# Layer 0's node-only work inside the ranking loops of two edge sorts, and the last stage's ranks beside its token network

### Which function is being tuned?

```python
xn = _layernorm(x, axis=-1)
x = x + _L0_gnn_ref(xn, edge_index, ...) + _L0_mix_ref(xn[None], ...)[0]      # layer 0
x = x + _L0_ffn_ref(_layernorm(x)[None], ..., L0_ffn_edge_index)[0]           # its own 65536 edges
...
def _L3_ffn_ref(x, attention_mask, wr, br, w1, b1, w2, b2):                   # the last stage
    weights = (jnp.einsum('bsd,do->bso', x, wr) + br)[..., 0]
    k = max(1, int(CAPACITY * s))
    kk = k - 1 if k > 1 else 1
    _, idx = jax.lax.top_k(weights, k)
    sel_idx = idx[:, :kk]
    sel = jnp.take_along_axis(x, sel_idx[:, :, None], axis=1)
    h = jax.nn.gelu(jnp.einsum('bkd,dh->bkh', sel, w1) + b1)
    y = jnp.einsum('bkh,hd->bkd', h, w2) + b2
    w_sel = jnp.take_along_axis(weights, sel_idx, axis=1)
    y = y * w_sel[..., None]
    processed = jnp.zeros_like(x).at[batch_idx, sel_idx].set(y)
    return processed + x
```

### What was edited?

Two objects, `DenseStart` and `DenseMix`, hold steps that `sort_edges` calls once per group on each engine's queue (`beside.tensor(pe, i)` and so on). `DenseStart` runs beside the first sort: a node tile enters every third group and passes through norm, transposes, K and V, the table's keys and values, Q, the grouped norms and the Gram step in about ten groups; table and query rows go to DRAM tile by tile. `DenseMix` runs beside the second sort, one tile a group: transpose, product with P2, add to X; then X is stored (`parked`). Q comes back by one load ahead of `edge_rows`, and both move in front of `layer0_graph`. The clearing of the DRAM buffers moves from the start into group 2 of the second loop. In the last stage the ranking becomes a hook of `perceptron`, with four y banks in place of two, and the gates are applied in a closing block.

```diff
-def sort_edges(nc, edge, src, dst, attr, E, const, name, inv_deg=None):
+def sort_edges(nc, edge, src, dst, attr, E, const, name, beside, inv_deg=None, clear=None):
...
                         sp.dma_start(key_row[:, i % 3, :, :].rearrange("p c e -> p (c e)"), ...).then_inc(came[i % 3], 16)
+                        beside.sync(sp, i)
+                        if clear is not None and i == 2:
+                            sp.wait_ge(cleaned, 1)
+                            for to in clear[1]:
+                                rows = to.shape[0] // 128
+                                sp.dma_start(to.rearrange("(p a) w -> p a w", p=128), clean[:, 0:rows, :]).then_inc(clear[2], 16)
+                    beside.sync_end(sp)
...
                         act.copy(table[:, i % 2, :, :], S_ps[0:T, :, :]).then_inc(copied, 1)
+                        beside.scalar(act, i)
...
                         ins.then_inc(looked, 1)
+                        beside.tensor(pe, i)
                         count(pe, i).then_inc(updated, 1)
...
                             pick(i - 1)
+                        beside.vector(dve, i)
...
+class DenseStart:
+    FIRST, EPS = 4, 1e-5
+    LAST = 3 * T + FIRST
...
+    def sync(self, sp, i):
...
+        if i == 2:
...
+                sp.dma_start(to, I[of].rearrange(rows, p=128)).then_inc(self.loaded, 16)
...
+        t = self.turn(i, self.FIRST + 6)
+        if t is not None:
+            sp.wait_ge(self.t_kept, t + 1)
+            sp.dma_start(self.table[t * NP:(t + 1) * NP, :], self.out[0:NP, t % 2, :]).then_inc(self.stored[t % 2], 16)
+        t = self.turn(i, self.FIRST + 7)
+        if t is not None:
+            sp.wait_ge(self.j_kept, t + 2)
+            sp.dma_start(self.queries[t * NP:(t + 1) * NP, :], self.q_out[0:NP, t % 2, :]).then_inc(self.q_stored[t % 2], 16)
...
+    def tensor(self, pe, i):
...
+        t = self.turn(i, self.FIRST + 1)
+        if t is not None:
+            pe.wait_ge(self.j_kept, t + 1)
+            for q in range(2):
+                ins = pe.matmul(a[0:NP, :], self.xT[:, t % 2, q, 0:NP], self.wk[:, q, :], start=(q == 0), stop=(q == 1))
+            ins.then_inc(self.m_made, 1)
...
+    def scalar(self, act, i):
...
+        t = self.turn(i, self.FIRST + 2)
+        if t is not None:
+            act.wait_ge(self.m_made, t + 1)
+            if t >= 3:
+                act.wait_ge(self.grammed, t - 2)
+            act.copy(self.kv[0:NP, t % 3, :], a[0:NP, :]).then_inc(self.m_kept, 1)
...
+    def vector(self, dve, i):
...
+        t = self.turn(i, self.FIRST + 3)
+        if t is not None:
+            dve.wait_ge(self.m_kept, t + 1)
+            for g in range(8):
+                dve.bn_stats(self.stats_k[0:NP, g, :], self.kv[0:NP, t % 3, g * 64:(g + 1) * 64])
...
+        t = self.turn(i, self.FIRST + 8)
+        if t is not None:
+            dve.wait_ge(self.applied, t + 1)
+            for n, op in ((0, ALU.mult), (1, ALU.add)):
+                for half in range(2):
+                    at = self.kv[0:NP, t % 3, half * D:(half + 1) * D].rearrange("p (h c) -> p h c", h=4)
+                    ins = dve.tensor_tensor(at, at, self.rows[0:NP, 2 * half + n, :].unsqueeze(1).to_broadcast([NP, 4, 64]), op)
...
+class DenseMix:
...
+        if i == T + 8:
+            sp.wait_ge(self.added, T)
+            sp.dma_start(table_rows(self.start.parked), self.X[0:NP, :, :]).then_inc(self.start.x_parked, 16)
...
+    def vector(self, dve, i):
+        t = i - 6
+        if 0 <= t < T:
+            dve.wait_ge(self.kept, t + 2)
+            dve.tensor_tensor(self.X[0:NP, t, :], self.X[0:NP, t, :], self.out[0:NP, t % 2, :], ALU.add).then_inc(self.added, 1)
...
-def layer0_graph(nc, I, X, inv_deg, edge, const):
+def layer0_graph(nc, I, X, start, edge, const):
...
-        tile_norm(nc, X, A, "a_norm")
...
-                project(nc, halves(XT), I["L0_mix_wkT"], D, put_rows(K), "am_k", loads=loads)
-                project(nc, halves(XT), I["L0_mix_wvT"], D, put_rows(V), "am_v")
...
-                gram(nc, V, K, VK, "am_g")
...
-                project(nc, halves(XT), None, D, put_rows(X, add=X), "am_x", bias=I["L0_mix_bo"], weights_sb=P2)
-            project(nc, halves(XT), I["L0_gnn_Wq"], D, put_rows(Q), "a_q")
...
-                project(nc, halves(XT), I["L0_gnn_Wkv"], 2 * D, put_rows(KV), "a_kv")
...
@@ perceptron
+                if aside is not None:
+                    sp.dma_start(aside[0], aside[1]).then_inc(aside_loaded, 16)
...
                         for t in TILES[c]:
                             n = s * T + t
+                            if aside is not None:
+                                aside[2](dve, t)
+                                dve.wait_ge(y_made, n + 1)
+                                dve.tensor_tensor(y[0:NP, t, :], y_bank[n % YB][0:NP, 0:D], b_last[s][0:NP, :], ALU.add).then_inc(y_free, 1)
+                                continue
...
@@ layer3_tokens
+            experts(nc, XT, [(I["L3_ffn_w1"], I["L3_ffn_b1"]), (I["L3_ffn_w2"], I["L3_ffn_b2"])], 1, ACT.Gelu_apprx_tanh, Y, "h_mlp",
+                    aside=(every[0:NP, :], along(stored_w.rearrange("n a -> (n a)"), NP), rank))
...
+                    dve.scalar_tensor_tensor(out=X[0:NP, t, :], in0=Y[0:NP, t, :], scalar=gates[0:NP, t, :], in1=X[0:NP, t, :], op0=ALU.mult, op1=ALU.add)
+            on_vector(nc, "h_close", close)
-            on_vector(nc, "h_rank", rank, loads=[(every[0:NP, :], along(stored_w.rearrange("n a -> (n a)"), NP))])
-        experts(nc, XT, ..., 1, ACT.Gelu_apprx_tanh, X, "h_mlp", gates=gates)
...
@@ program
+            start = DenseStart(nc, j, I, X, const)
+            sort_edges(nc, main, I["src"], I["dst"], I["edge_attr_2"], E_MAIN, const, "em", start, inv_deg)
...
+            sort_edges(nc, gat, I["gat_src"], I["gat_dst"], None, E_GAT, const, "eg", DenseMix(start), clear=(share, spans, cleared))
+            start.load_queries(j)
+            edge_rows(nc, main, const, "mr")
+            layer0_graph(nc, I, X, start, main, const)
```

305 lines of the change are left out of this document (246 added, 59 removed).

### What did one profiled run look like?

The page is one execution under the profiler, slowest core; times in us unless marked ns, Lnnn a source line. Parts: engine busy times, 40 slices in busy tenths (PEclk is TensorE's granted clock), DMA queues, the critical chain, the costliest instruction groups (busy, mean ns, idle before and its releaser), DMA issues. The chain is left out here.

```text
span 13550.6 us, 109178 instructions
## 1 busy us (share of the span) xinstructions
PE 7491.2 (55%) x30838; PEld 5941.3 (44%) x30838; DVE 6206.9 (46%) x16506; ACT 1753.3 (13%) x4332; POOL 6051.1 (45%) x6195
## 2 busy tenths in 40 slices
PE   3433434257666445576677663545575936666535
PEld 2333333235554345554466532333454735545423
DVE  5555655448887422222122144666531134444454
ACT  0000000001111111111022111111111201111001
POOL 0666466126665066612666505666401036666000
PEclk9999999877777655588788786777787967777767
DMA  1111111036667011101333601222503323337000
GB/s 63 55 54 53 37 52 54 11 112 184 184 183 148 21 8 8 8 16 53 93 91 91 80 7 42 47 47 48 33 7 104 105 63 95 95 95 87 16 8 16
DMA packets 446700, 872.06 MB, mean 64 GB/s; under 512 B 172091, under 2 KB 258477, under 8 KB 445363
## 3 DMA queue, kind: packets, MB, share of 16 engines
q0 software_dynamic: 277568, 621.62, 21.3%
q1 hardware_dynamic: 168554, 243.62, 5.6%
HBM read 811.93 MB, written 52.88 MB: 64 GB/s over the span
## 5 line engine op out<-in xcount | busy, mean ns | idle before, releaser
L552 POOL DMA_INDIRECT ee_rows<-e_table,net_mr_data x1000 | 1005.2, 1005 | 958.4 <-POOLq L1659 468.1
L552 POOL DMA_INDIRECT ge_rows<-g_table,net_mr_data x1000 | 965.3, 965 | 647.4 <-issue 286.1
L858 POOL DMA_INDIRECT ce_rows<-c_table,net_mr_data x1000 | 947.8, 948 | 499.4 <-issue 233.5
L387 POOL DMA_INDIRECT main_slots<-em_load,em_where x784 | 804.4, 1026 | 642.6 <-DVE em_where L362 394.5
L552 POOL DMA_INDIRECT ae_rows<-a_table,net_mr_data x752 | 734.1, 976 | 525.9 <-issue 218.3
L589 PE MATMUL ee_part_ps<-ee_message,net_eye 125*125 125x256 f32 x2000 | 572.7, 450 | 603.5 <-ACT ee_part L658 372.2
L552 POOL DMA_INDIRECT be_rows<-b_table,b_br_data x728 | 699.5, 961 | 420.1 <-issue 208.4
L346 PE MATMUL em_look_ps<-em_table,em_hot_tT 25*128 25x125 f32 x1568 | 366.9, 421 | 721.0 <-issue 607.0
L589 PEld LDWEIGHTS ee_part_ps<-ee_message,net_eye 125*125 125x125 f32 x2000 | 450.2, 230 | 708.4 <-issue 620.0
L589 PE MATMUL ge_part_ps<-ge_rows,net_eye 125*125 125x256 f32 x2000 | 600.2, 466 | 250.5 <-ACT ge_part L658 243.7
L387 POOL DMA_INDIRECT gat_slots<-eg_load,eg_where x512 | 525.8, 1027 | 382.7 <-DVE eg_where L362 220.0
(11 more groups left out here) (1009 smaller groups left out, 17313.5 us busy)
## 6 DMA issues: line engine op xcount, KB each, us to landing
em_key_row<-main_keys SPq DMA_DIRECT2D x98, 512.0 KB
f_w<-in_L_ffn_W_dram SPq DMA_DIRECT2D x40, 1024.0 KB, 5.0
eg_key_row<-gat_keys SPq DMA_DIRECT2D x64, 512.0 KB
ce_rows<-c_table,net_mr_data POOLq DMA_INDIRECT x1000
ee_rows<-e_table,net_mr_data POOLq DMA_INDIRECT x1000
ge_rows<-g_table,net_mr_data POOLq DMA_INDIRECT x1000
main_slots<-em_load,em_where POOLq DMA_INDIRECT x784
ae_rows<-a_table,net_mr_data POOLq DMA_INDIRECT x752
```

Of the source, the lines that this page charges most:

```text
L387: pool.indirect_dma_start(edge["slots"], bass.IndirectOffsetOnAxis(ap=where[:, c:c + 1], axis=0), load[:, c, :], None).then_inc(scattered, 16)
L552: pool.indirect_dma_start(rows[n][:, s, :], None, table, bass.IndirectOffsetOnAxis(ap=data[:, g, s, 0:1].bitcast(I32), axis=0)).then_inc(g ...
L858: pool.indirect_dma_start(rows[:, g % RING, s, :], None, table, bass.IndirectOffsetOnAxis(ap=data[:, g, s, 0:1].bitcast(I32), axis=0)).the ...
```

### How fast was the old version?

| | us |
|---|---|
| runs of the kernel before, median of 3 (lowest, highest) | 13636.05 (13633.91, 13657.95) |
| the profiled execution, its own time | 13552.31 |
| its span, from first to last instruction | 13550.6 |
| VectorE busy in the span | 6206.9 |
| TensorE busy (weight loads) | 7491.2 (5941.3) |
| GpSimd busy | 6051.1 |

### Faster or slower?

The kernel now needs 3.5% less time.

The changed kernel takes 13153.64 us in the median (13145.65 to 13163.28), the kernel before 13634.98: a ratio of 0.9646, 95% interval 0.9634 to 0.9658. That is 481 us less; forecast were 438 (13198 us), in a range of 13060 to 13400. The profiled execution of the changed kernel takes 13145.65 us, that of the kernel before took 13552.31. The first is one of the runs behind its median; the second lies 84 us under its own. In later sessions the medians of the same kernel before lay at 13639, 13560, 13572 and 13652 us (the first and the third on one chip).

The account below looks back on a forecast made before the run. GpSimd's scatters were taken to bound the first ranking loop, with a faster but held front. Savings of 565 us less 127 paid gave 438 net, from the median 13636.05 to 13198 us, range 13060 to 13400.

Parts of the forecast that it names:

- Part 1: Between edge rows and edge pass: the node-only work of layer 0 and its store leave their stage, saving 408 us.
- Part 2: First ranking loop: the price of the node work there, +80 us (bounds 0 and +157), and +5 for weights and extra block.
- the restart after every dry point for price: First loop: after each GpSimd dry point there is no backlog, so every added microsecond counts; a ground for +80.
- Part 3: Second ranking loop: added tile work, and the clearing and X's store ahead of key rows, +15 us (bounds 0 and 60).
- signs of being wrong: Would show it wrong: first loop under 1180 or over 1400, remote waits on ScalarE, late key rows, token-network clock 0.5.
- Part 4: Start: the blank block goes (9.5 us) and the first sort's loads no longer follow the clearing (14), saving 23 us.
- part 5: Ahead of the edge rows: the queries' reload of 3.2 MB, before the sorted rows' read on SP, costs 27 us.
- Part 6: Last stage: ranking runs beside the token network, VectorE the bound by a little; 352 us become 218, saving 134.
- the 152 us of VectorE from 49 on: Last stage: VectorE's remaining ranking, 25 evacuations and hand-offs take 152 us after the first token output, ending at 201.
- Rival (a): First loop: front not covered, the 157 us count in full, and the second loop pays 35; 13295 us, chance 0.18.
- Rival (b): Last stage: ranking does not hide, TensorE falls to the lower clock, only 30 of 134 saved; 13302 us, chance 0.07.
- Rival (c): Both ranking loops: each group with dense work takes one more late semaphore, 884 us; 13987 us, chance 0.08 including lesser cases.

Follow-up runs that it names:

- thin runs: The kernel before and the changed kernel, each with one scatter of eight per group in both sorts; first loop 635.8 and 760.4 us.
- more3: The changed kernel with each of the grouped norms' products made three times on VectorE; ratio to the kernel before 0.9638.
- best1: The changed kernel with the queries' reload inside the second sort loop, ranking from last tile to first, and a zero tile half as long; 13123.14 us.
- lean: The changed kernel with one of eight narrow statistics and aggregates and one of four products a tile on VectorE; ratio to the kernel before 0.9657.
- pe_lean: The changed kernel with half of the node work's projections on TensorE left out in the first loop; ratio to the kernel before 0.9661.
- hollow: The changed kernel with the first loop's node work cut down on TensorE, ScalarE and VectorE, waits and signals kept; ratio to the kernel before 0.9633.
- after_again: The changed kernel run once more without an edit; 13107.13 us, ratio to the kernel before 0.9655.
- thin_before: The kernel before with one scatter of eight per group in both sorts; first loop 635.8 us.

### Why was the prediction right, step by step?

- **What bounds the loop** (GpSimd's stream, a front that is faster but held): right, and shown by the thin runs. The Trainium skill ("VectorE: DVE Perf Modes", section The TRN2 errata) warns that high-rate semaphore increments from one engine can deadlock another, and wants dense ones from several engines spaced. No run here shows a deadlock. The compute engines signalled as often in the thin kernels, without one late semaphore; they are late only beside GpSimd's full stream.
- **Part 1, 408 us**: 410 to 415 measured.
- **Part 2, +80 and +5 in the first loop**: sign and range were right, the size was 24 to 50, and its ground was wrong. The failed step is "the restart after every dry point for price": VectorE's added time was taken as half paid. VectorE's added time was too high as well (0.14 and 0.08 us for a narrow statistic and an aggregate, from 27.9 and 16.1 us for 200 each, where 0.2 and 0.15 were taken; 124.6 us of front, not 157). GpSimd's dry gaps, forecast to grow by about 80 us, grew by 23 to 44: its waits for `em_where`, without the first, were 132 to 144 us in the three executions without node work, 167 and 176 with it. That is nearly all of the loop's growth. In the variants too the loop is 1050 to 1075 us of scatters and short gaps plus this dry time (131 us in more3, 198 in best1). So what the loop pays is GpSimd waiting for a late front. And more3 shows that VectorE's time is not paid at a fixed rate. A possible reason is that it takes the place of being held: the "remote" time of the table's copy is 857.6 to 892.6 us in the three executions without node work, 736.7 and 667.9 with the change and 617.9 in more3. But it is 679.5 in lean, so this is not shown, and what makes the front late by 24 to 50 us stays open.
- **The same part, TensorE**: 1.07 us for a 512-wide step (L1989), not the 0.61 of the earlier trace rows, which came from a stage at a granted 0.80; 11.0 us a tile (91.6 + 91.2 + 48.0 + 30.3 + 14.8, over 25), not 5.3. Taking part of it away changed nothing that can be told from the loop's spread (pe_lean).
- **GpSimd charged with nothing for the new products**: right within 8 us (812.1 beside 803.8 to 808.8). With three times the products (more3) it is 817.8, with a quarter of them (hollow) 819.7. By the second half of the rule in the Trainium skill ("SBUF — State Buffer", section SBUF: two separate sides), that two SBUF inputs on VectorE lock out a GpSimd operation that reads SBUF, the prediction's estimate was 42 us more. The traces do not show that for these scatters.
- **Part 3, +15**: 4 to 20 measured. One of the signs of being wrong, a key row that lands after VectorE asks for it, did come: behind the clearing, once in the second loop, for 12 us (here in after_again). GpSimd still had scatters to do, and the dry gap after it was 4.3 us, close to the 3 taken for this.

```profile
1703.34 0.74 DVE L385 TENSOR_SCALAR eg_hot_tT<-eg_tile_row,net_up 25x1024 f32<-25x1024 f32 x1 [11.99 <-DMA eg_key_row<-gat_keys]
```

Not in the sum were 5 us between the loops, in which GpSimd clears the zero tile ahead of the second sort:

```profile
1539.06 4.84 POOL L175 MEMSET eg_clean<- 128x5632 f32 x1
```

- **Part 4, 23, and part 5, 27**: 22 to 23, and 26.6 to 27.
- **Part 6, 134**: the mechanism was right (VectorE becomes the bound by a little), the size 123. The mis-sized term is the 152 us of VectorE from 49 on, which took it to be busy without a break. The ranking is uneven over the tiles, so VectorE waits 19.7 us more (36.6 less the first 16.9) and ends at 218, not at 201; the closing block took 11 and not 17. Ranked the other way round (best1) 18 come back.
- **Rival (a)**, the front not covered: out, as the loop grew by 24 to 50 us and not by 157. The 56 of 98 groups counted for it are late semaphores; GpSimd itself waited for the front 30 times. **Rival (b)**, a low clock in the network: out, 0.99 granted. **Rival (c)**, one more late semaphore a group: out; the new copies on ScalarE have 0.0 us of idle time ahead, and "remote" has fallen.

The errors, 35 to 60 us too dear in the first loop and 11 too cheap in the last stage, partly cancel, so the total is nearer than the first loop's term was. The forecast of 13198 was 44 us high.

### What carries over to other kernels?

This loop, which is bound by one engine's stream of indirect transfers, took in work that lengthens the free front by 125 us for 24 to 50, and 68 us more on VectorE showed no cost on top; measure the front's own pace by thinning the stream before deciding what fits. A load that a later stage needs should go behind an earlier loop's rows, not ahead of the next stage's first read: there it cost all of its 27 us. Where two streams meet tile by tile and one has uneven steps, put its long ones first.

### What did the runs show of the hardware that was not expected?

Semaphores from TensorE to ScalarE arrive late only while GpSimd issues one scatter after another. The longest case in the kernel before is a count that ends at 1366.15 and a copy that starts 29 us later:

```profile
1365.14 1.01 PE L237 MATMUL em_S_ps<-em_hot_l,em_hot_t 128*25 128x125 bf16 x8
...
1395.57 1.00 ACT L333 COPY em_table<-em_S_ps 25x1024 f32<-25x1024 f32 x1 [34.20 <-remote]
```

With one scatter in eight, no copy in the 98 groups of thin_before started over 0.6 us after its count. Why, no run here tells.

The clock column's 1.00 in the kernel before's sort loops is not a level at which TensorE ran. A look-up of 16 steps there, in a window (955 to 975) with 1.00:

```profile
955.66 3.74 PE L346 MATMUL em_look_ps<-em_table,em_hot_tT 25*128 25x125 f32 x16 [19.38 <-issue]
...
955.00:975.00 20.00, 10.71 (x54) 9.83 (x55) 15.20 (x80) 2.57 (x3) 15.17 (x14) 1.00 0.21 65
```

The same look-up in the changed kernel, twice in TensorE's timeline, and a window for each:

```profile
420.71 2.23 PE L359 MATMUL em_look_ps<-em_table,em_hot_tT 25*128 25x125 f32 x16 [1.14 <-issue]
433.69 3.74 PE L359 MATMUL em_look_ps<-em_table,em_hot_tT 25*128 25x125 f32 x16 [6.85 <-issue]
...
419.00:422.40 3.40, 2.26 (x24) 2.11 (x24) 3.40 (x26) 1.99 (x3) 2.48 (x4) 1.00 0.07 6
...
430.00:438.00 8.00, 4.32 (x18) 3.91 (x18) 3.05 (x21) 4.23 (x11) 5.87 (x8) 0.50 0.30 109
```

3.74 us is what it takes at a granted 0.50 (the 1.2 GHz level), and that was also its length in the kernel before. In hollow, whose column reads 0.50 through the first loop, a look-up step takes 421 ns in the mean, the same as in the kernel before at 1.00; in the changed kernel it takes 391. With the node work TensorE idles less ahead of its look-ups (536 us in place of 721), and some of them run at the higher level. Here a step's own length, not the column, tells which level it had.
